# Chunk sums and carried states of a selective scan: the (state, chunk) axis laid out by token group

### Which function is being tuned?

```python
xz = silu(einsum('oc,bchw->bohw', in_proj_w, gn(x)) + in_proj_b)
x_ssm, res, gate = split(xz, 3, axis=1)
xf = silu(depthwise_conv3(x_ssm) + dw_b)
x_h = gather(xf.reshape(B, heads, d_head, N), perm)
dbc = einsum('oc,bcn->bon', dbc_w, xf) + dbc_b       # 1 + 2*S rows a head
dt, B_t, C_t = softplus(dbc[0]), dbc[1:1+S], dbc[1+S:]   # each gathered by perm
# selective scan over the tokens, per head
dA = exp(dt * A);  dB = dt * B_t
h_t = dA_t * h_(t-1) + dB_t * x_t                    # state: d_head x S
y_t = sum_s h_t[:, s] * C_t[s]  + D * x_t
y = gather(y, inverse perm) * silu(gate) + res
x = x + silu(out_proj_w @ y + out_proj_b)
x = x + (last_w @ gn(x) + last_bias)
```

### What was edited?

The (state, chunk) axis of one half used to run over 8 states, each with the half's 16 chunks. Now it runs over 4 token groups, each with 8 states of the group's own 4 chunks, so a group owns 32 neighbouring columns. `w_own` and `v_own` hold only those 32 columns a group (256 elements a partition in all, where `w_wide` and `v_wide` held 1024). The eight chunk-sum matmuls of a head take 32 weight columns each and write one quadrant of 32 output partitions, each with its own start and stop, where before four matmuls accumulated over all 128 partitions. Two transposes a head (four groups at once) take the place of eight, and ScalarE copies them in four pieces of 32 partitions into `vt`, whose other rows are zeroed once at the start. The scan uses of the PSUM banks a head go from 12 to 11. `v_own` no longer shares `wide` with other data, so its wait for the earlier matmuls on `wide` is gone. The constant masks and the row order of `a_col` follow the new axis.

```diff
-    put("own_chunk", (CT * np.arange(GJ)[None, :, None] + chunk[:, None, None]) == np.arange(CJ)[None, None, :])
+    put("own_chunk", chunk[:, None] == np.arange(CT)[None, :])
...
-B_CB, B_SUM, B_VT, B_H, B_Y, B_USES = 0, 4, 5, 7, 8, 12
+B_CB, B_SUM, B_VT, B_H, B_Y, B_USES = 0, 4, 5, 6, 7, 11
...
-        v_wide = wide[:, G * P:2 * G * P].rearrange("p (g s c) -> p g s c", g=G, s=S)
-        w_wide = sb("w_wide", [P, G, S, CJ])
+        v_own = sb("v_own", [P, G, S, CT])
+        w_own = sb("w_own", [P, G, S, CT])
...
                     for j in range(NJ):
                         for gg in range(GJ):
                             g = j * GJ + gg
-                            mm = nc.tensor.matmul(b_ps[B_SUM % B_BANKS][:, j * DH:(j + 1) * DH],
-                                                  w_wide[:, g, :, :].rearrange("p s c -> p (s c)"), xp[:, h, g, 0:DH],
-                                                  start=gg == 0, stop=gg == GJ - 1)
+                            mm = nc.tensor.matmul(b_ps[B_SUM % B_BANKS][gg * Q:(gg + 1) * Q, j * DH:(j + 1) * DH],
+                                                  w_own[:, g, :, :].rearrange("p s c -> p (s c)"), xp[:, h, g, 0:DH],
+                                                  start=True, stop=True)
                     mm.then_inc(b_ready, 1)
 
-                    pe.wait_ge(s_vwide, hb + 1)
-                    for q in range(2):
-                        use = B_VT + q
-                        after(pe, *b_free(hb, use))
-                        for gg in range(G // 2):
-                            mm = nc.tensor.transpose(b_ps[use % B_BANKS][:, gg * P:(gg + 1) * P],
-                                                     v_wide[:, q * (G // 2) + gg, :, :].rearrange("p s c -> p (s c)"), ident)
-                        mm.then_inc(b_ready, 1)
+                    pe.wait_ge(s_vown, hb + 1)
+                    after(pe, *b_free(hb, B_VT))
+                    for j in range(NJ):
+                        mm = nc.tensor.transpose(b_ps[B_VT % B_BANKS][:, j * P:(j + 1) * P],
+                                                 v_own[:, j * GJ:(j + 1) * GJ, :, :].rearrange("p g s c -> p (g s c)"), ident)
+                    mm.then_inc(b_ready, 1)
...
-                    for q in range(2):
-                        use = B_VT + q
-                        act.wait_ge(b_ready, hb * B_USES + use + 1)
-                        nc.scalar.activation(vt[:, q * (G // 2):(q + 1) * (G // 2), :].rearrange("p g t -> p (g t)"),
-                                             b_ps[use % B_BANKS][:, :], ACT.Copy).then_inc(b_out[use % B_BANKS], 1)
+                    if isinstance(b, int) and hb == 0:
+                        act.wait_ge(s_vzero, 1)
+                    act.wait_ge(b_ready, hb * B_USES + B_VT + 1)
+                    for gg in range(GJ):
+                        own = slice(gg * Q, (gg + 1) * Q)
+                        ins = nc.scalar.activation(vt[:, :, :].rearrange("p (j g) t -> p g j t", j=NJ)[own, gg, :, :],
+                                                   b_ps[B_VT % B_BANKS][own, 0:NJ * P].rearrange("p (j t) -> p j t", j=NJ), ACT.Copy)
+                    ins.then_inc(b_out[B_VT % B_BANKS], 1)
...
-                        V.tensor_tensor(link_t[:, a, :, :], link[:, h, j0, j1 * CJ:(j1 + 1) * CJ].unsqueeze(1).broadcast_to((P, S, CJ)),
-                                        chain[:, mask, :, :], ALU.mult).then_inc(s_link, 1)
+                        V.tensor_tensor(link_t[:, a, :, :, :],
+                                        link[:, h, j0, j1 * CJ:(j1 + 1) * CJ].rearrange("p (g c) -> p g c", g=GJ).unsqueeze(2).broadcast_to((P, GJ, S, CT)),
+                                        chain[:, mask, :, :, :], ALU.mult).then_inc(s_link, 1)
...
+            nc.gpsimd.memset(vt[:, :, :], 0.0).then_inc(s_vzero, 1)
...
-                for j in range(NJ):
-                    part = slice(j * GJ, (j + 1) * GJ)
-                    ins = nc.gpsimd.tensor_tensor(dst[:, part, :, :], src.rearrange("p s g -> p g s")[:, part, :].unsqueeze(3).broadcast_to((P, GJ, S, CJ)),
-                                                  own_chunk.unsqueeze(2).broadcast_to((P, GJ, S, CJ)), ALU.mult)
-                return ins
+                return nc.gpsimd.tensor_tensor(dst[:, :, :, :], src.rearrange("p s g -> p g s").unsqueeze(3).broadcast_to((P, G, S, CT)),
+                                               own_chunk.unsqueeze(1).unsqueeze(1).broadcast_to((P, G, S, CT)), ALU.mult)
...
-                    pool.wait_ge(b_ready, hb * B_USES + B_CB + S // 2)
-                    spread_chunks(v_wide, v_in[:, h, :, :]).then_inc(s_vwide, 1)
+                    after(pool, b_ready, (hb - 1) * B_USES + B_VT + 1)
+                    spread_chunks(v_own, v_in[:, h, :, :]).then_inc(s_vown, 1)
```

More of the change, by code:

```diff
@@ L55 @@
 for _name, _w in (("ident", P), ("after_u", P), ("upto_t", P), ("same_chunk", P), ("tl_upto", Q), ("tl_eq", Q),
-                  ("own_chunk", GJ * CJ), ("pick_chunk", G * NCH), ("later_chunk", NJ * P), ("before_c", NCH),
+                  ("own_chunk", CT), ("pick_chunk", G * NCH), ("later_chunk", NJ * P), ("before_c", NCH),
                   ("chain", 2 * P), ("group_mean", P), ("tie", P), ("half", 2 * KT), ("zx", G), ("zy", G)):
@@ L81, in constants @@
     put("tl_eq", lane[:, None] == np.arange(Q)[None, :])
-    put("own_chunk", (CT * np.arange(GJ)[None, :, None] + chunk[:, None, None]) == np.arange(CJ)[None, None, :])
+    put("own_chunk", chunk[:, None] == np.arange(CT)[None, :])
     put("pick_chunk", (CT * np.arange(G)[None, :, None] + chunk[:, None, None]) == np.arange(NCH)[None, None, :])
     k = np.arange(NCH)
-    src = CJ * np.arange(NJ)[:, None] + (p % CJ)[None, :]
+    slot = CT * (p // Q) + p % CT
+    state = (p // CT) % S
+    src = CJ * np.arange(NJ)[:, None] + slot[None, :]
     put("later_chunk", k[:, None, None] > src[None, :, :])
     put("before_c", k[:, None] < k[None, :])
-    same_s = (p // CJ)[:, None] == (p // CJ)[None, :]
-    put("chain", np.stack([same_s & ((p % CJ)[:, None] < (p % CJ)[None, :]), same_s], 1))
+    same_s = state[:, None] == state[None, :]
+    put("chain", np.stack([same_s & (slot[:, None] < slot[None, :]), same_s], 1))
     put("group_mean", ((p // GPC)[:, None] == (p // GPC)[None, :]) / np.float32(GPC))
@@ L157, in build @@
         tl_upto, tl_eq = k("tl_upto"), k("tl_eq")
-        own_chunk = k("own_chunk").rearrange("p (g c) -> p g c", g=GJ)
+        own_chunk = k("own_chunk")
         pick_chunk = k("pick_chunk").rearrange("p (g c) -> p g c", g=G)
@@ L161, in build @@
         before_c = k("before_c")
-        chain = k("chain").rearrange("p (a s c) -> p a s c", a=2, s=S)
+        chain = k("chain").rearrange("p (a g s c) -> p a g s c", a=2, g=GJ, s=S)
         group_mean, tie, minus_half, zx, zy = k("group_mean"), k("tie"), k("half"), k("zx"), k("zy")
@@ L187, in build @@
         link = sb("link", [P, NH, NJ, NCH])
-        link_t = sb("link_t", [P, 3, S, CJ])
+        link_t = sb("link_t", [P, 3, GJ, S, CT])
         d_rhs = sb("d_rhs", [P, NH, G, Q])
@@ L296, in build @@
         s_trhs = sem("s_trhs")
-        s_wwide = sem("s_wwide")
-        s_vwide = sem("s_vwide")
+        s_wown = sem("s_wown")
+        s_vown = sem("s_vown")
+        s_vzero = sem("s_vzero")
         s_link = sem("s_link")
@@ L335, in b_done @@
             n, m = bank(b_out, use)
-            return b_out[n], hb * (B_USES // B_BANKS) + m + 1
+            return b_out[n], hb * ((B_USES - n + B_BANKS - 1) // B_BANKS) + m + 1
         def a_free(b, use):
@@ L581, in scan_step @@
                 elif step == 2:
-                    pe.wait_ge(s_wwide, hb + 1)
+                    pe.wait_ge(s_wown, hb + 1)
                     after(pe, *b_free(hb, B_SUM))
@@ L606, in scan_step @@
                     hp = b_ps[B_H % B_BANKS]
-                    lt = link_t[:, :, :, :].rearrange("p a s c -> p a (s c)")
+                    lt = link_t[:, :, :, :, :].rearrange("p a g s c -> p a (g s c)")
                     nc.tensor.matmul(hp[:, 0:DH], lt[:, 0, :], s_sb[:, 0, :], start=True, stop=True)
@@ L619, in scan_out @@
                     pe.wait_ge(s_mblk, hb + 1)
-                    pe.wait_ge(*b_done(hb, B_VT + 1))
+                    pe.wait_ge(*b_done(hb, B_VT))
                     pe.wait_ge(*b_done(hb, B_H))
@@ L1164, in scan_sums @@
                                 tot[:, :].unsqueeze(2).broadcast_to((NCH, NH, NCH)), ALU.mult).then_inc(s_trhs, 1)
-                after(dve, s_vwide, b * NH)
+                after(dve, s_vown, b * NH)
                 V.tensor_tensor(v_in[:, :, :, :], fsum[:, :, :].unsqueeze(2).broadcast_to((P, NH, S, G)),
@@ L1185, in scan_step @@
                     dve.wait_ge(s_dt, (b + 1) * DT_STEPS)
-                    after(dve, s_wwide, hb)
+                    after(dve, s_wown, hb)
                     V.tensor_tensor(w_end[:, :, :], decay[:, :, :].rearrange("p s (g q) -> p s g q", g=G)[:, :, :, Q - 1],
@@ L1416, in scan_step @@
```

(4 more changed lines are left out.)

### Where does the old version spend its time?

How to read it: one execution, slowest core, us unless ns; L and a number is a source line. 1 busy time by engine, 2 the same in 40 slices (tenths; PEclk the granted TensorE clock), 3 DMA queues, 4 the chain that set the end, 5 groups by cost and what they waited for, 6 DMA issues and landing times. The chain is left out here.

```text
span 1623.3 us, 16591 instructions
## 1 busy us (share of the span) xinstructions
PE 1372.9 (85%) x5645; PEld 714.3 (44%) x5645; DVE 832.2 (51%) x1249; ACT 710.6 (44%) x950; POOL 551.7 (34%) x587
## 2 busy tenths in 40 slices
PE   0645674999989998999899998999899978988996
PEld 0222441454535553555445453555355534544442
DVE  4854562736465555554474646545564335354223
ACT  3233332632762465433563375345553344334223
POOL 0032337330833146321732164313633073214200
PEclk9877777999999999999999999999999997998997
DMA  5203007010531026000611035001601060104001
GB/s 206 78 30 132 26 7 242 17 52 1 173 146 52 1 81 237 20 32 9 239 68 52 0 124 193 26 26 57 209 7 46 4 235 28 52 0 156 26 1 52
DMA packets 63457, 127.62 MB, mean 79 GB/s; under 512 B 7840, under 2 KB 40624, under 8 KB 63280
## 3 DMA queue, kind: packets, MB, share of 16 engines
q1 hardware_dynamic: 49680, 92.26, 16.1%
q0 software_dynamic: 12288, 34.68, 6.5%
q10 hardware_dynamic: 1440, 0.05, 0.1%
HBM read 75.51 MB, written 51.45 MB: 78 GB/s over the span
## 5 line engine op out<-in xcount | busy, mean ns | idle before, releaser
L656 PE MATMUL c_ps<-u,out_w 128*128 128x512 f32 x512 | 225.1, 596 | 9.1 <-DVE u L1253 9.1
L510 PE MATMUL c_ps<-xn,in_w 128*128 128x512 f16 x512 | 197.3, 385 | 14.0 <-DVE xn L1119 14.0
L511 PE MATMUL c_ps<-xn,in_w 128*128 128x512 f16 x512 | 197.6, 386 | 0.0
L512 PE MATMUL c_ps<-xn,in_w 128*128 128x512 f16 x512 | 197.3, 385 | 0.0
L510 PE MATMUL a_ps<-decay,in_w 128*128 128x512 f16 x256 | 106.9, 418 | 79.4 <-ACT rows_sb L789 69.0
L1445 POOL DMA_INDIRECT rows<-rows_sb,idx_a x128 | 139.7, 1092 | 36.8 <-issue 30.5
L656 PEld LDWEIGHTS c_ps<-u,out_w 128*128 128x128 f32 x512 | 96.1, 190 | 127.3 <-issue 114.7
L869 ACT ACTIVATE rt<-c_ps,out_b 128x512 f32<-128x512 f32 x64 | 44.0, 687 | 239.0 <-PE c_ps L656 239.0
L1340 POOL TENSOR_TENSOR rs<-gv,cst 128x4 f32<-128x4 f32 (+1 forms) x11 | 14.7, 1332 | 391.9 <-DVE gv L1060 381.0
L1366 POOL DMA_INDIRECT yg<-y_rows,idx_c x128 | 127.4, 995 | 38.0 <-issue 37.2
L1261 DVE TENSOR_TENSOR x<-x,rt 128x512 f32<-128x512 f32 x64 | 44.3, 693 | 161.7 <-ACT rt L869 161.7
(11 more groups left out here) (188 smaller groups left out, 2593.2 us busy)
## 6 DMA issues: line engine op xcount, KB each, us to landing
xp<-rows SPq DMA_DIRECT2D x16, 1092.0 KB, 7.6
xa<-in_x SPq DMA_DIRECT2D x8, 2048.0 KB, 10.5
y_rows<-xp SPq DMA_DIRECT2D x16, 1024.0 KB, 4.5
x<-in_x SPq DMA_DIRECT2D x32, 512.0 KB, 4.5
out<-x SPq DMA_DIRECT2D x32, 512.0 KB, 3.0
xn<-in_in_w SPq DMA_DIRECT2D x1, 2048.0 KB, 7.6
rows<-rows_sb,idx_a POOLq DMA_INDIRECT x128, 2.6
yg<-y_rows,idx_c POOLq DMA_INDIRECT x128, 2.9
```

The lines of the kernel that those rows point to most:

```text
L510: nc.tensor.matmul(out, w[:, 0, kt, cols], hi[kt], start=kt == 0, stop=False)
L511: nc.tensor.matmul(out, w[:, 0, kt, cols], lo[kt], start=False, stop=False)
L512: mm = nc.tensor.matmul(out, w[:, 1, kt, cols], hi[kt], start=False, stop=kt == KT - 1)
L656: mm = nc.tensor.matmul(c_ps[c_bank(use)][:, :], out_w[:, kt, m * P:(m + 1) * P], u[:, kt, :], start=kt == 0, stop=kt == KT - 1)
```

### How fast was the old version?

| what | value |
|---|---|
| time, median of 3 runs | 1626.51 us (1623.7 to 1626.57) |
| span of the profiled execution | 1623.3 us |
| TensorE matmul busy (PE) | 1372.9 us, 85% |
| TensorE weight load busy (PEld) | 714.3 us, 44% |
| VectorE busy (DVE) | 832.2 us, 51% |
| ScalarE busy (ACT) | 710.6 us, 44% |
| GpSimd busy (POOL) | 551.7 us, 34% |

### Did it help?

Run time went down by 3.2%.

The changed kernel takes 1573.67 us (median of 4 runs, 1571.91 to 1576.94), against 1626.14 us before (4 runs). The ratio is 0.968, with a 95% interval of 0.966 to 0.970: 52.5 us less.

What follows compares the result with a forecast made beforehand. The prediction took TensorE to bound the mixing stage. From 1626.5 us it took 17 for the transposes and 26 for the chunk sums and added 3 for switches: about 1586 us, range 1565 to 1609.

Steps and rivals of the forecast that it cites:

- TensorE sets the pace of the mixing stage: Mixing stage: TensorE has a matmul in flight for 103.44 of 106.00 us, so its time comes off almost one for one.
- neighbouring products overlap only in part: Chunk sums: second pass beside the next product's first, 9 steps in place of 16, saving 1.6 us a head, 26 us.
- the case of four abreast: Chunk sums: products running four abreast would save up to 2.6 us a head, 42 us in all.
- the six transposes and the second bank's wait: Transposes of a head on TensorE: 1.5 us down to about 0.4 us, 1.1 us a head, about 17 us over 16 heads.
- switches between full and narrow weights: TensorE, between full and narrow weights: a cost of 3 us, taken off the gain.
- narrow loads might stop hiding behind the matmuls: Rival, chunk sums: 16 exposed loads add 3.1 us a head, 49 us, less 17, for 1658 us; slower: chance 0.04.
- the smaller GpSimd and the split ScalarE work lie off the path: GpSimd spreads a quarter of the elements; ScalarE's four narrow copies replace two of 595 ns, roughly a draw; TensorE does not wait.
- the term of the chunk sums: Chunk sums on TensorE: 3.62 us a head falls to about 2.0 us, saving 26 us in all.

### What the prediction had right, and the step that it had wrong

The main cause: the eight chunk-sum products of a head now write four different quadrants of output partitions, and TensorE runs them four abreast. Their stretch on TensorE fell from 3.62 to 1.07 us a head, their busy time from 58.7 to 17.1 us. With the same narrow products all sent to one quadrant the stretch was 3.64 us a head again and the kernel took 1607.6 us; with 128 weight columns in place of 32 the stretch was 3.62 us and the kernel took 1606.5 us; the changed kernel takes 1573.7 us. Each product is two passes (two records) of TensorE, sixteen a head. "The piece" below is a head's chunk sums with the transposes behind them, from the start of the last half-precision matmul ahead of them to the start of the first one behind; it took 5.02 us and takes 1.58.

**That TensorE sets the pace of the mixing stage, so that its time comes off one for one: right for 14 of the 16 heads.** In one batch's mixing it was busy for 103.44 of 106.00 us, and is for 97.20 of 99.10 us. The best check is the time from one head to the next, read at ScalarE's copy of the sums. Before:

```profile
1031.04 0.60 ACT L825 ACTIVATE s_sb<-b_ps 128x512 f32<-128x512 f32 x1 [2.67 <-PE b_ps L588]
...
1084.39 0.60 ACT L825 ACTIVATE s_sb<-b_ps 128x512 f32<-128x512 f32 x1 [2.67 <-PE b_ps L588]
```

And after:

```profile
999.84 0.60 ACT L826 ACTIVATE s_sb<-b_ps 128x512 f32<-128x512 f32 x1 [0.25 <-PE b_ps L591]
...
1049.76 0.60 ACT L826 ACTIVATE s_sb<-b_ps 128x512 f32<-128x512 f32 x1 [0.25 <-PE b_ps L591]
```

The step went from 53.35 to 49.92 us, 3.43 us less, against 3.44 us that the piece itself lost. Nothing was given back inside the stage.

The two heads of the first batch are another case, and the prediction counted them with the rest. They are scanned before any mixing stage runs beside them, and there TensorE waits for VectorE's link matrices behind the piece. In the first head the time from the sums to the products that link them was 180.54 - 171.35 = 9.19 us and is 181.37 - 172.63 = 8.74 us, though the sums themselves lost 2.56 us. Before:

```profile
171.35 3.63 PE L588 MATMUL b_ps<-xp,w_wide 128*128 128x256 f32 x16
...
180.54 1.22 PE L608 MATMUL b_ps<-s_sb,link_t 128*128 128x256 f32 x2 [3.50 <-DVE link_t L1222]
```

And after:

```profile
172.63 1.07 PE L591 MATMUL b_ps<-xp,w_own 128*32 128x256 f32 x16
...
181.37 1.22 PE L609 MATMUL b_ps<-s_sb,link_t 128*128 128x256 f32 x2 [7.29 <-DVE link_t L1226]
```

**That neighbouring products overlap only in part, the second pass of one beside the first pass of the next, 9 steps in place of 16, for 1.6 us a head and 26 us in all: wrong, too small.** The passes start in four rounds of four, 0.22 us apart, so there are 4 steps. Against the same narrow products in one quadrant the piece is 4.16 - 1.58 = 2.58 us shorter, 36 us over 14 heads. That is the case of four abreast, which the prediction set at up to 2.6 us a head. Nor does the overlap hang on neighbours: with the two products of each quadrant put side by side in the program, the kernel took 1576.6 us and the sums 1.10 us a head. Whether TensorE's queue looks past a blocked pass or the compiled order of the passes differs from the program's is not shown.

The Trainium skill, "TensorEngine Tiling (Array Packing)", Tiling Modes, Key Properties, says that the tiles of the array work independently, so that different tiles can load weights and multiply in parallel; the rounds of four agree. "TensorE: Matmul & The Clock Gate" of the Trainium skill, Measured speedup vs the span model, has 2.38 times for three narrow products. Here, with four quadrants, the time from the first sum to the first transpose fell from 3.58 us with one quadrant to 1.00 us, 3.6 times.

**That the six transposes and the second bank's wait are worth 17 us: right.** With the sums alone put back to full width, the kernel kept 20.0 us of its gain, and the piece 1.13 us a head, 16 us over 14 heads. The 4 us between the two numbers stay open: they lie outside the piece. Of those 1.13 us, 0.66 are six transposes at 0.11 us (with eight transposes again the kernel took 1582.7 us, 9.0 us more). The remaining 0.47 us go with the second bank, whose wait had been 0.25 us.

**3 us for switches between full and narrow weights: right in kind, a little small.** No row of the kernel before had a price for it. The first narrow pass starts 0.31 us after the last full-width one, where a full-width pass starts 0.22 us after it, and the sums in one quadrant take 3.58 us from start to start where full width takes 3.45. Between the kernel with full-width sums and the one with narrow sums in one quadrant, the whole piece is 4.16 - 3.89 = 0.27 us longer for being narrow, about 4 us over 14 heads. The price rests on the traces: the times of the two kernels, 1606.5 and 1607.6 us, the second from one run, are only 1.1 us apart. The Trainium skill, "TensorEngine Tiling (Array Packing)", Tiling Modes, Key Properties, says that a change of tiling mode drains TensorE; the late first pass agrees with that.

**That narrow loads might stop hiding behind the matmuls, for 1658 us: did not happen, but for the first load of a head.** The loads ran beside the matmuls and each other, 6.7 us busy in all for 256 loads of 108 ns. Only the first one stopped hiding. Before, it started together with the last half-precision matmul, at 1027.17 us; now it starts with the first narrow pass, 0.31 us after that matmul:

```profile
1027.17 1.92 PEld L588 LDWEIGHTS b_ps<-xp,w_wide 128*128 128x128 f32 x9
```

```profile
998.71 0.59 PEld L591 LDWEIGHTS b_ps<-xp,w_own 128*32 128x32 f32 x16 [0.42 <-issue]
```

Its cost is in the late first pass above.

**That the smaller GpSimd and the split ScalarE work lie off the path: right as far as the traces show.** ScalarE's copies of the transposes went from 18.8 to 23.8 us busy, and GpSimd fell by 58 us, with the step from head to head explained by TensorE alone. TensorE's only wait for the spread weights, 2.6 us before the transposes, is in the first batch.

The forecast was 1586 us, 12 us above the measured 1573.7 us. Most of that is the term of the chunk sums: with the switches taken off it stood at 26 - 3 = 23 us, and putting the sums back to full width cost 32.8 us. The rest of the change was set at 17 us and kept 20.0. The step that was mis-sized is how many passes overlap. In part the sum came out close by luck: every term was multiplied by 16 heads where 14 gain, which made it too large, and it had nothing for the 4 us that lie outside the piece, which made it too small.

### What carries over to other kernels?

If the weights of several TensorE products are mostly structural zeros, give each group of products its own 32 columns and its own quadrant of 32 output partitions: here this made TensorE's piece with eight fp32 products of 256 columns 2.3 us shorter a head, switches included, with the same number of passes. The narrowing alone gains nothing; the different output quadrants do, so look at how many passes start together, not at the mean time of one. And price a repeated short instruction by adding some in a row: the group's busy time over its count put a transpose at 0.15 us, six more of them cost 0.11 us each. Then multiply by the stages in which the engine sets the pace: 2.31 and 0.66 us a head came out as 32.8 and 9.0 us, which is 14 heads and not 16.

### What was not expected of the hardware?

The order of the narrow products in the program does not matter at this distance: with the quadrants written 0,0,1,1,2,2,3,3 the first four passes still started within 0.05 us, and the sums took 1.10 in place of 1.07 us. "TensorE: Matmul & The Clock Gate" of the Trainium skill, The mechanism, under "What overlaps and what doesn't", describes matmuls as a strict first-in first-out row. If the passes had been issued in the program's order, that would have given about 2.3 us here; the measurement says otherwise for the program's order, and the order in which the passes were issued is not seen. One trace of it is left: with the quadrants in pairs, the starts of a round are 13 to 14 ns apart, where in the changed kernel they are 7 ns apart and all four fit into 0.03 us:

```profile
998.70:998.73 0.03, 0.02 (x4) 0.03 (x4) 1.00 0.00 0
```

That would fit a blocked pass standing between two that start, and looked past. It is a reading and not shown.

TensorE's waits moved. The products that link the chunk sums now wait more for VectorE's link matrices, and the output projection behind them waits less for VectorE's `u`. The two groups with their waits, before:

```profile
L656 PE MATMUL c_ps<-u,out_w 128*128 128x512 f32 x512 | 225.1, 596 | 9.1 <-DVE u L1253 9.1
...
L608 PE MATMUL b_ps<-s_sb,link_t 128*128 128x256 f32 x32 | 10.8, 421 | 6.0 <-DVE link_t L1222 6.0
```

And after:

```profile
L657 PE MATMUL c_ps<-u,out_w 128*128 128x512 f32 x512 | 225.0, 595 | 3.4 <-DVE u L1258 3.4
...
L609 PE MATMUL b_ps<-s_sb,link_t 128*128 128x256 f32 x32 | 12.0, 459 | 15.4 <-DVE link_t L1226 15.4
```

Together they rose from 15.1 to 18.8 us, and all of the rise is in the first batch: in its two heads the wait for the link matrices went from 3.50 + 2.48 to 7.29 + 4.35 us, and took up what the shorter sums had freed. In the other 14 heads TensorE waited 5.7 us in all for `u`, and now waits 3.8 us in all for the link matrices. Read from these waits alone, and not tried in a run: a further cut of TensorE's piece 2 would first meet the link matrices of VectorE.
